# One block for node, edge and output stage of a graph attention kernel, tile-row gathers split in three, and the loop's direct loads divided between two queues

**Trace summary.** The page is one execution under the profiler, slowest core; times in us unless marked ns, Lnnn a source line. Parts: engine busy times, 40 slices in busy tenths (PEclk is TensorE's granted clock), DMA queues, the critical chain, the costliest instruction groups (busy, mean ns, idle before and its releaser), DMA issues. The chain is left out here.

```text
span 2453.0 us, 42538 instructions
## 1 busy us (share of the span) xinstructions
PE 1788.6 (73%) x10766; PEld 1111.6 (45%) x10766; DVE 1731.4 (71%) x2875; ACT 913.2 (37%) x1929; POOL 1770.9 (72%) x1869
## 2 busy tenths in 40 slices
PE   5406787877777777777777878777777777778177
PEld 4404444444444444444444444444444444444155
DVE  7736677777777777777777777777777777777355
ACT  5302343434334434333333434333343333334111
POOL 4567777777777777777777777777777777776374
PEclk9758888988888888888888888889888888889566
DMA  7468777777777777777777777777777777774254
GB/s 243 151 174 253 222 224 224 227 223 234 220 227 229 225 226 240 220 232 222 223 223 225 225 223 230 226 226 231 224 237 219 228 233 225 225 224 137 102 146 158
DMA packets 395523, 527.87 MB, mean 215 GB/s; under 512 B 82285, under 2 KB 301297, under 8 KB 382178
## 3 DMA queue, kind: packets, MB, share of 16 engines
q1 hardware_dynamic: 317586, 339.87, 44.3%
q0 software_dynamic: 59616, 119.35, 19.6%
q10 hardware_dynamic: 18288, 68.29, 7.6%
HBM read 442.67 MB, written 84.57 MB: 215 GB/s over the span
## 5 line engine op out<-in xcount | busy, mean ns | idle before, releaser
L718 POOL DMA_INDIRECT qsrc<-q_tab,idx_sb x1664 | 1576.8, 948 | 516.2 <-issue 497.9
L777 PE MATMUL qs_ps<-ident,qsrc 128*128 128x128 f32 x1664 | 306.2, 313 | 459.4 <-DMA qsrc<-q_tab,idx_sb 450.1
L941 DVE SCALAR_TENSOR_TENSOR prod<-k_ps,bk_col,kq 128x512 f32<-128x512 f32 x416 | 309.1, 743 | 464.3 <-PE lg_ps L747 442.2
L839 ACT COPY kq<-qd_ps 128x512 f32<-128x512 f32 x416 | 242.6, 583 | 901.0 <-PE qd_ps L768 895.3
L768 PE MATMUL qd_ps<-onehot,window 128*128 128x128 f32 x3328 | 525.3, 311 | 4.5 <-DVE onehot L931 4.5
L777 PEld LDWEIGHTS qs_ps<-ident,qsrc 128*128 128x128 f32 x1664 | 198.0, 155 | 725.7 <-issue 678.7
L757 PE MATMUL k_ps<-ea_sb,wk_sb 128*128 128x512 f32 x832 | 481.4, 664 | 55.3 <-DMA ea_sb<-in_ea 55.3
L945 DVE TENSOR_TENSOR prod<-qs_ps,kq 128x1024 f32<-128x1024 f32 x416 | 505.3, 1215 | 0.0
L768 PEld LDWEIGHTS qd_ps<-onehot,window 128*128 128x128 f32 x3328 | 490.4, 226 | 6.1 <-issue 6.1
L833 ACT ACTIVATE kq<-k_ps,bk_col 128x512 f32<-128x512 f32 x416 | 286.0, 688 | 213.0 <-PE k_ps L757 145.2
L747 PE MATMUL lg_ps<-prod,heads 128*32 128x384 f32 x3328 | 357.9, 503 | 1.5 <-DVE prod L945 1.5
(11 more groups left out here) (147 smaller groups left out, 1034.9 us busy)
## 6 DMA issues: line engine op xcount, KB each, us to landing
ea_sb<-in_ea SPq DMA_DIRECT2D x104, 1024.0 KB
window<-q_tab SPq DMA_DIRECT2D x1664, 64.0 KB
state<-rows ACTq DMA_DIRECT2D x104, 576.0 KB
near_sb<-near_tab SPq DMA_DIRECT2D x104, 512.0 KB
pa_sb<-pa_tab SPq DMA_DIRECT2D x104, 258.0 KB
qsrc<-q_tab,idx_sb POOLq DMA_INDIRECT x1664
xs<-in_x SPq DMA_DIRECT2D x28, 448.0 KB, 5.4
q_tab<-qs SPq DMA_DIRECT2D x14, 448.0 KB, 2.7
```

Of the source, the lines that this page charges most:

```text
L718: pool.indirect_dma_start(out=qsrc[:, r, j, :], out_offset=None, in_=q_tab, in_offset=bass.IndirectOffsetOnAxis(ap=idx_sb[:, q, g * GRP + ...
L777: t = nc.tensor.transpose(qs_ps[:, m % 2, j * P:(j + 1) * P], qsrc[:, r, j, :], ident[:, :])
L839: nc.scalar.copy(kq[:, m % 2, 1, :], qd_ps[:, :]).then_inc(qd_copied, 1)
L941: nc.vector.scalar_tensor_tensor(out=prod[:, g % 2, 2, :], in0=k_ps[:, g % 2, :], scalar=bk_col[:, 0:1], in1=kq[:, g % 2, 1, :], op0=ALU.a ...
```

**Timings so far.**

| | before |
|---|---|
| median of 3 runs | 2455.67 us (2454.73 to 2461.15) |
| the profiled execution, own time | 2454.85 us |
| its span | 2453.0 us |
| TensorE busy | 1788.6 us (73%) |
| VectorE busy | 1731.4 us (71%) |
| GpSimd busy | 1770.9 us (72%) |
| ScalarE busy | 913.2 us (37%) |
| granted TensorE clock, mean | 0.839 |

**Reference program.**

```python
h = jnp.maximum(_layernorm(x, axis=-1), 0.0)
q = (node_h @ Wq.T + bq).reshape(N, NUM_HEADS, HEAD_DIM)      # node_h is h
k = (edge_h @ Wk.T + bk).reshape(-1, NUM_HEADS, HEAD_DIM)
v = (node_h @ Wv.T + bv).reshape(N, NUM_HEADS, HEAD_DIM)
qs, qd = (q[src], q[dst])
in_m = jnp.sum(qs * k, axis=-1)
out_m = jnp.sum(qd * k, axis=-1)
diag_m = jnp.sum(qs * qd, axis=-1)
att = jnp.power(distance, lam)
score = (_segment_softmax(in_m * SCALE, dst, N) + _segment_softmax(out_m * SCALE, dst, N)
         + _segment_softmax(diag_m * SCALE, dst, N)) * att
h = jax.ops.segment_sum(score[..., None] * v[dst], dst, num_segments=N)
out = h @ Wo.T + bo                                          # then leaky_relu, and x is added
```

**Change tried.** All three stages stand in one block: where a block ended, each engine waits for the semaphores that it needs (nodes_done, edges_done). GpSimd fetches 6 of the 9 batches of tile rows ahead of the loop, 2 behind it and 1 behind the fix gather, in four buffers in place of two; the source gathers wait for q_tab alone, and the first 28 gathers of the output stage are issued in the edge stage's stream. VectorE does the marks behind the node steps and not in them, two counts in the node stage, four in the first four units of the loop, three behind it. In the loop ScalarE's queue loads the edge features, the offsets and the penalties; SyncE's keeps the node rows (and the indices). ScalarE's queue also stores pa_tab. q and v stores have semaphores of their own.

```diff
+NEARLY = 6
+BUF = (0, 1, 2, 3, 0, 1, 2, 3, 2)
+PLACED = NEARLY * LB - 1
...
-        rows_i = sb("rows_i", [P, 2, LB * P], I32)
+        rows_i = sb("rows_i", [P, 4, LB * P], I32)
...
+        def fetch_rows(pool, m, tile_i):
+
+            if BUF[m] in BUF[:m]:
+                pool.wait_ge(rows_used, max(k for k in range(m) if BUF[k] == BUF[m]) + 1)
+            pool.sem_inc(rows_turns, 1)
+            for j in range(LB):
+                pool.indirect_dma_start(out=rows_i[:, BUF[m], j * P:(j + 1) * P], out_offset=None, in_=dst_rows,
+                                        in_offset=bass.IndirectOffsetOnAxis(
+                                            ap=tile_i[:, m * LB + j:m * LB + j + 1], axis=0)
+                                        ).then_inc(rows_in[BUF[m]], 16)
...
+        block = ctx.enter_context(nc.Block())
+
+        nodes_done = node_pass(nc, locals())
+        edges_done = edge_pass(nc, locals())
...
+            act.wait_ge(pen_ready, 1)
+            act.wait_ge(pa_heads, 2)
+            for a in range(A - 1):
+                act.dma_start(pa_tab[:, :, a * W1:(a + 1) * W1], pa[:, :, 0, :]).then_inc(pa_out, 16)
...
-            for m in range(NB):
-                batch(m)
+            pool.wait_ge(tiles_ready, 2)
+            for m in range(NEARLY):
+                fetch_rows(pool, m, tile_i)
...
-                if w == 2:
-                    marks()
-                count(dve, w - 1)
-            dve.wait_ge(step, 18)
+                if w == 3 or w == 4:
+                    count(dve, w - 3)
+            marks()
+            dve.wait_ge(step, 17)
...
+        def nodes_done(eng):
+
+            eng.wait_ge(h_ready, NSTEP)
+            eng.wait_ge(hT_copied, NSTEP)
+            eng.wait_ge(qv_copied, 2 * NSTEP)
+            eng.wait_ge(pa_ready, 1)
+            for b in range(2):
+                eng.wait_ge(q_out[b], 16 * (NSTEP // 2))
+                eng.wait_ge(v_out[b], 16 * (NSTEP // 2))
+            eng.wait_ge(zeros_out, 16)
+            eng.wait_ge(near_out, 16 * NSUP)
+            eng.wait_ge(pa_out, 16 * A)
...
-                need(sp, onehot_ready, NG * (u - QUAD + 1))
-                sp.dma_start(near_sb[:, q, :, :].rearrange("p m i -> p (m i)"),
-                             near_tab[bass.ds(u % NSUP, 1), bass.ds(u // NSUP, 1), :, :].rearrange(
-                                 "a c m i -> (a c) (m i)").to_broadcast([P, SUP * P])).then_inc(near_in[q], 16)
-                need(sp, k_ready, NG * (u - QUAD + 1))
-                sp.dma_start(ea_sb[:, q, :], ea[bass.ds(u, 1), :, :].rearrange("a p n -> (a p) n")
-                             ).then_inc(ea_in[q], 16)
...
+            for b in range(2):
+                pool.wait_ge(env["q_out"][b], 16 * (NSTEP // 2))
+            pool.wait_ge(env["zeros_out"], 16)
             over_units(pool, unit)
 
+            for m in range(NEARLY, NB - 1):
+                fetch_rows(pool, m, tile_i)
             for b in range(2):
                 pool.wait_ge(rows_out[b], 16 * (NCOL // 2))
             pool.indirect_dma_start(out=fix[:, :, :].rearrange("p k c -> p (k c)"), out_offset=None, in_=state,
                                     in_offset=bass.IndirectOffsetOnAxis(ap=fix_i[:, 0:1], axis=0)
                                     ).then_inc(fix_in, 16)
+            fetch_rows(pool, NB - 1, tile_i)
             pool.wait_ge(fixed_ready, 1)
...
+            pool.wait_ge(edge_step, 20)
+            pool.wait_ge(env["rows_used"], NEARLY)
             pool.wait_ge(fix_out, 16)
+            pool.sem_inc(pool_turns, 1)
+            for k in range(RST):
+                fetch_results(pool, k)
...
+            def load_edges(u, q):
+                need(act, qd_ready, NG * (u - QUAD + 1))
+                need(act, k_ready, NG * (u - QUAD + 1))
+                act.dma_start(near_sb[:, q, :, :].rearrange("p m i -> p (m i)"),
+                              near_tab[bass.ds(u % NSUP, 1), bass.ds(u // NSUP, 1), :, :].rearrange(
+                                  "a c m i -> (a c) (m i)").to_broadcast([P, SUP * P])).then_inc(near_in[q], 16)
+                act.dma_start(ea_sb[:, q, :], ea[bass.ds(u, 1), :, :].rearrange("a p n -> (a p) n")
+                              ).then_inc(ea_in[q], 16)
+
+            def load_marks(u, q):
+                need(act, weighted_ready, u - QUAD + 1)
+                act.dma_start(pa_sb[:, q, :, :].rearrange("p k i -> p (k i)"),
+                              pa_tab[bass.ds(u % NSUP * SUP, SUP), bass.ds(u // NSUP, 1), :].to_broadcast(
+                                  [SUP, H, (A + 1) * W1])).then_inc(pa_in[q], 16)
+
+            def load_ahead(h, q):
+
+                if not isinstance(h, int) or h < NQUAD - 1:
+                    load_edges(QUAD * (h + 1) + q, q)
+                if not isinstance(h, int) or QUAD * h + q + 2 < NCOL:
+                    load_marks(QUAD * h + q + 2, (q + 2) % QUAD)
...
+                    if g == 3:
+                        load_ahead(h, q)
...
+                early = isinstance(h, int) and h == 0
                 for g in range(NG):
                     products(h, q, g)
+                    if early and g == 2:
+                        count(dve, NEARLY - QUAD + q)
+                    if early and q == QUAD - 1 and g == 2:
+                        dve.wait_ge(env["rows_used"], NEARLY)
+                        place(0, PLACED, 0)
...
             dve.wait_ge(heads_summed, NGRP)
+            count(dve, NEARLY)
             join_ends()
             join_fix()
+            for m in range(NEARLY + 1, NB):
+                count(dve, m)
+            dve.wait_ge(env["rows_used"], NB)
+            place(PLACED, NT, 20)
+
+        def edges_done(eng):
+
+            for b in range(2):
+                eng.wait_ge(rows_out[b], 16 * (NCOL // 2))
+            eng.wait_ge(carry_turned, 1)
+            eng.wait_ge(cfac_ready, 1)
+            eng.wait_ge(fix_out, 16)
+            eng.wait_ge(edge_step, 40)
...
         @block.gpsimd
         def _(pool):
-            for k in range(NSTEP):
-                need(pool, step[1], k - RST + 1)
+            for k in range(RST, NSTEP):
+                pool.wait_ge(step[1], k - RST + 1)
                 pool.sem_inc(pool_turns, 1)
```

More of the change, by code:

```diff
@@ L94, in gnn_kernel @@
         cnt = sb("cnt", [P, NN])
-        rows_i = sb("rows_i", [P, 2, LB * P], I32)
+        qsrc = sb("qsrc", [P, RING, GRP, F])
+        q_in = [sem(f"q_in{r}") for r in range(RING)]
+        rows_i = sb("rows_i", [P, 4, LB * P], I32)
+        st = rows_i[:, 0:2, :].rearrange("p b n -> p (b n)").bitcast(F32)[:, 0:RST * HALF * ROW].rearrange(
+            "p (r t k) -> p r t k", r=RST, t=HALF)
+        st_in = [sem(f"st_in{r}") for r in range(RST)]
         le = sb("le", [P, LB, P])
@@ L98, in gnn_kernel @@
         idx_in = [sem(f"idx_in{q}") for q in range(QUAD)]
-        rows_in = [sem("rows_in0"), sem("rows_in1")]
+        rows_in = [sem(f"rows_in{r}") for r in range(4)]
         rows_used = sem("rows_used")
+        rows_turns = sem("rows_turns")
+        bases_in = sem("bases_in")
+        q_out = [sem("q_out0"), sem("q_out1")]
+        zeros_out = sem("zeros_out")
+        tile_i = sb("tile_i", [P, NN], I32)
         le_ready = sem("le_ready")
@@ L117, in count, with fetch_sources, fetch_results @@
             nc.vector.tensor_reduce(cnt[:, m * LB:(m + 1) * LB], le[:, :, :], AX_X, ALU.add).then_inc(rows_used, 1)
-        node_pass(nc, locals())
-        edge_pass(nc, locals())
+        def fetch_rows(pool, m, tile_i):
[7 more added lines that the diff above has]
+                                        ).then_inc(rows_in[BUF[m]], 16)
+        def fetch_sources(pool, q, g):
+            for j in range(GRP):
+                r = (NG * q + g) % RING
+                pool.indirect_dma_start(out=qsrc[:, r, j, :], out_offset=None, in_=q_tab,
+                                        in_offset=bass.IndirectOffsetOnAxis(
+                                            ap=idx_sb[:, q, g * GRP + j:g * GRP + j + 1], axis=0)
+                                        ).then_inc(q_in[r], 16)
+        def fetch_results(pool, k):
+            for j in range(HALF):
+                at = k * HALF + j + 1
+                pool.indirect_dma_start(out=st[:, k % RST, j, :], out_offset=None, in_=state,
+                                        in_offset=bass.IndirectOffsetOnAxis(ap=last_i[:, at:at + 1], axis=0)
+                                        ).then_inc(st_in[k % RST], 16)
+        block = ctx.enter_context(nc.Block())
+        nodes_done = node_pass(nc, locals())
+        edges_done = edge_pass(nc, locals())
         out_pass(nc, locals())
@@ L128, in node_pass @@
         "bases", "fix_i", "whole_pen", "cont_pen", "pa_tab"))
-    rows_i, rows_in, rows_used, idx, idx_sb, idx_in, count = (env[k] for k in (
-        "rows_i", "rows_in", "rows_used", "idx", "idx_sb", "idx_in", "count"))
+    rows_i, tile_i, idx, idx_sb, idx_in, count, fetch_rows, fetch_sources = (env[k] for k in (
```

(125 more changed lines are left out.)

52 lines of the change are left out of this document (20 added, 32 removed).

**Effect.** The edit saved 2.3% of the run time.

| | before | after |
|---|---|---|
| median | 2456.81 us (4 runs) | 2400.11 us (4 runs, 2396.45 to 2401.85) |
| ratio, 95% interval | | 0.9765 [0.9747, 0.9783] |
| span of the profiled execution | 2453.0 us | 2399.0 us |
| granted TensorE clock, mean | 0.839 | 0.846 |
| GpSimd busy | 1770.9 us (72%) | 1779.7 us (74%) |

The kernel became 2.35% faster: 56.7 us by the medians, 54.0 us between the two profiled spans. The loop's lines first: the costliest group of the page after, and the busy time of each engine in 100 us of the middle of the loop (start:end, length, then PE, PEld, DVE, ACT, POOL busy with counts, granted clock, DMA share, GB/s).

The account below looks back on a forecast made before the run. GpSimd's issue of 1863 gathers was taken to set the pace. The sum 2455.7 - 65 + 5 + 1 - 1 + 3 = 2399 us became 2395 us, as some costs may hide; 8 in 10 between 2382 and 2416 us.

Parts of the forecast that it names:

- the 3 us of the out stage: Out stage: its first steps come later, behind two counts and a placing; some 3 us may reach the end.
- The source gathers start near 113 us, 65 us gained: Ahead of the loop: q's last store lands near 112 us, so the first source gather moves from 178.07 us.
- Where the 33 moved gathers hide: Behind the loop: 22 row gathers fill 26.4 us of drain; eleven more stand between fix and its store.
- Behind the loop, 1 us lost and 1 us gained: 22 row gathers (27.5 us) overfill the drain, 1 us lost; fix-to-store and boundary changes together gain 1 us.
- Moving the loads to another queue changes nothing in the loop: Loop: GpSimd's gathers set the pace, so moving direct loads between queues changes nothing there.
- First units of the loop: 5 us of cost: First four units: four counts and the placing, 20 us of VectorE, may cost 5 us.
- a ring of 40 us: Loop start: penalties land near 138 us, inside the 40 us that the ring of eight groups allows.
- The rest of the loop: no change: Loop: 1664 gathers at 1.252 us each, 2083.8 us, paced by GpSimd, with no slack to give.
- The way to slower: Loop: three loads delay ScalarE's copies, 1 us a unit over 104 units, ending near 2495 us; slower 0.05.

**Why the prediction was right.**

**The main cause.** GpSimd's queue of 1863 gathers, one per 1.25 us, sets the time, and the change took idle time out of that queue: 33 gathers went into stretches behind the loop where it had stood still (worth 24 us), and its waits between row gathers and at the ends of the two blocks shrank. The first source gather starts at 109.45 us in place of 178.07, 68.6 us earlier; 14.6 us of that are paid back in and behind the loop, which leaves 54.0 us of span and 56.7 us by the medians (ratio 0.9765 [0.9747, 0.9783]). That GpSimd's gathers pace the loop was shown by leaving out one source gather of sixteen, and its transfer, with the work of all other engines kept: the source gathers' stretch fell by 127.3 us for 104 gathers, 1.22 us each, while TensorE and VectorE did 7% more in the same time and the DMA engines moved 239 GB/s for 226 (one run).

The forecast was 2395 us in a range of 2382 to 2416 us; the measured 2400.11 us lie 5 us above it. The forecast had added its terms up to 2399 us and taken 4 off because some costs might hide; only the 3 us of the out stage did not show. That the sum itself came so near is in part luck: the start of the gathers, the first units, the rest of the loop and the out stage were each missed by some 4 us, two of them one way and two the other. Point by point:

- **The source gathers start near 113 us, 65 us gained.** They started at 109.45. The estimate of the last q store, 106 us, met 106.20, though it rested on six counts ahead of that store in the kernel before: there were five, and the sixth began at 130.21, beside the store's issue at 130.32. The store landed 3.25 us after its issue, not 6. Waits for free buffers of the row gathers were put at 10 us; those gathers lost 3.1 us beyond their spacing, and their queue then stood still 8.1 us for the store. This term was 4 us short.
- **Where the 33 moved gathers hide.** The forecast counted them as filling 26.4 us of drain and 9.1 us of waiting for the fix, both idle in the kernel before. With all 99 tile rows gathered ahead of the loop again, and the one block kept, both idle stretches came back (26.10 and 9.19 us) and the kernel took 2424.5 us. So 24 of the 57 us are this hiding. The other 32 us (29.9 between the profiled spans) are there in that kernel: its source gathers start at 153.85 us in place of 178.07, as 15.3 us of waits between the row gathers and 8.9 us of the gap at the block's end are gone; the gap of 9.2 us ahead of the result gathers is 2.1; 2.6 us come off behind the last gather, and the loop gives 4.1 us back.
- **Behind the loop, 1 us lost and 1 us gained.** From the last source gather's end to the first result gather it took 48.2 us in place of 46.6: 1.6 us lost. The forecast had the three parts in the right places: the drain of 26.4 us, with 22 row gathers in it, became 28.9, the 9.1 us between fix and its store became 15.3, and the boundary of 9.2 us became 2.1. Two of the row gathers took 2.03 and 2.13 us, beside the usual 0.95; they ran under two of VectorE's counts.
- **Moving the loads to another queue changes nothing in the loop.** With them put back on SyncE's queue the kernel took 2394.95 us, 5 us below the change with overlapping intervals. None of the gain is theirs. The Trainium skill, DMA: Bandwidth & Descriptors, section "Issuing engines are not separate DMA queues", says that transfers started by different engines run on the same 16 DMA engines, and that starting them on several saves only the starting engine's own time; by that rule, the trace agrees: between 400 and 2000 us the DMA engines moved 226 GB/s before, after, and with the loads back on one queue.
- **First units of the loop: 5 us of cost.** This term was undersized. The first 128 source gathers took 171.8 us in place of 162.2, 9.6 us more. The forecast named VectorE's four counts and the placing; with these moved to the last four units the first 128 took 163.8 us. It did not name the edge features and offsets of four units, issued at once beside the first node rows: with only two units issued first, the 128 took 167.0 us, with the loads on one queue 167.2. The forecast also held that a ring of 40 us would cover the late start of the loads. It was used up: 32 gathers from 109.45 us fill it near 149.5, and TensorE's first work on node rows began at 150.11. Of the 9.6 us, 3.6 were waits that either edit removed. The other 6.0 us were gathers that took longer by themselves, a cost that the forecast left out: every gather that started during the compare of a count ended about 0.8 us behind that compare. The four under the counts took 3.3 us more than usual, four under VectorE's last work of the node stage 4.0 us, against 1.8 us for two before the change.
- **The rest of the loop: no change.** Its spacing went from 1.2513 to 1.2540 us, 4 us over 1408 gathers. With the loads back on one queue it was 1.2511, with the counts late and the loads still divided 1.2522, with two units' loads first 1.2533. The mean gather lasted 954 ns after the change, 948 before, and 950 to 952 in the experiments. A cause is not settled; the size is that of the spread between these profiles.
- **3 us in the out stage.** None: behind the last gather 21.0 us passed in place of 22.1. The forecast had the first steps come later, and they did not: VectorE's first result step began 10.7 us after the first result gather, before the change 13.2. The result gathers, 122.5 us for 98, still came slower than the steps used them; VectorE waited 3.8 us for the last ones.
- **The way to slower** was that loads in ScalarE's stream would hold up its copies, 1 us a unit. It did not happen: GpSimd waited for TensorE's turning of source rows 7.5 us in all, in 22 waits, against 9.0 us in 30 before; it also waited 2.2 us in 3 waits for the source offsets.

The end of the chain of waits after the change shows the last gather's data landing behind its profiled work:

```profile
2377.03 3.04 DMA rows_i<-state,last_i
2380.07 0.02 issue
2380.09 1.21 DVE rden L1343
```

The gather's row ends at 2377.98 us, and VectorE starts 2.1 us later. The Trainium skill, Perfetto Trace Analysis, section "DMA Instruction — SWDGE (GPSIMD)", says that the profiled end of such an instruction is when its descriptors have been made, not when the data has moved; by that rule, the trace agrees: the 0.95 us in each gather's row are GpSimd's own cost, and the landing comes on top.

**What to carry to other kernels.**

When one engine issues a long series of equal pieces and never waits in the loop, take the time of the kernel as pieces times spacing plus that engine's idle stretches, and look for those at stage borders: in the kernel before they were 29.4 us between the row gathers, 9.2 us ahead of the loop, and 26.4, 9.1 and 9.2 us behind it. A loop with VectorE and TensorE at three quarters busy told nothing of them. Work of that engine that is needed late belongs in its own idle stretches (33 gathers behind the loop were worth 24 us), and small work of other engines moved into the first or the last units of such a loop is not free: moved to the last four units, four counts no longer cost 8 us at the start of the loop, but 6.5 us of idle stood behind it, and the kernel took 2398.44 us in place of 2400.11. A change that bundles three things can hold one that brings nothing; putting only the loads back on one queue showed it in one run.

**What the runs showed of the hardware that was not expected.**

GpSimd's gather is nearly constant, 0.94 or 0.95 us of work and 0.30 of issue, whatever it gathers (512 B tile rows, 512 B node rows, 288 B state rows). The exceptions follow VectorE. In the changed kernel's trace 38 gathers took over 0.98 us, up to 2.62 us, and 36 of them ended 0.80 to 0.83 us behind the end of a VectorE instruction. All eight gathers that started during the compare of a count, whose two inputs lie in SBUF, took 1.50 to 2.33 us; the nine that started during the sum behind it took 0.94 to 0.97, and the 318 that started during the loop's longest product, which reads PSUM and SBUF, 0.94 to 0.96. The profile shows no wait for it, as the time stands in the gather's own row. No run here changed the compare alone, so what of it matters is not shown.

Between 400 and 2000 us the mean granted clock rose from 0.86 to 0.90, between the levels of 1.2 and 2.4 GHz, when one gather of sixteen was left out and TensorE did 8301 matmuls in place of 7739 (busy 1293 us for 1241): one run, in which a TensorE that waits less had the higher level more of the time.
